# Two-layer cross attention on one core: the second layer's q and k projected in four 32-column tiles and laid out through DRAM, jobs dealt out anew over the blocks

## The diff under test

- `q2` and `k2`: the weights are no longer repeated. Each projection is eight matmuls in place of two: four quarters of 128 positions, each into its own 32 output rows of `spare`, for each of the two channel halves. ScalarE and VectorE make the two parts from 128x128, and two DMA steps, out to DRAM and back with a broadcast, lay them out as the rows that `s2` reads; `s2` waits for the second step (`spread_q2`, `spread_k2`; the latter is alike). `q2` moves to block 38 and the first `s2` to block 40.
- `q` and `k`: the rest of the split, a VectorE operation on PSUM, becomes a second ScalarE copy out of PSUM and a GpSimd subtraction; `q` and `k` have a buffer each.
- `v` and `v2` go from one ring job each to two `spare` jobs each; the transposes `t2` go from four `spare` jobs to two ring jobs; each `o2` job is cut over two blocks.
- `UNITS` and the table `AT` are dealt out anew; the VectorE steps `moments` and `x shift` are cut over two blocks each.

```diff
-UNITS = (2, 2, 1, 1, 2, 2, 1, 2, 1, 1, 2, 1, 2, 1, 1, 2, 1, 1, 2, 1, 1, 2)
+UNITS = (2, 1, 2, 1, 2, 1, 1, 1, 1, 1, 1, 2, 2, 1, 1, 2, 1, 1, 2, 2, 2, 2)
 assert len(UNITS) == BLOCKS and sum(UNITS) == STEPS
 
 
 AT = {
-    ("k", 0): -55, ("k", 1): -52, ("q", 0): -48, ("q", 1): -46, ("shift", 0): -10, ("shift", 1): 1, ("k2", 0): 24,
-    ("q2", 0): 37, ("s2", 0): 39, ("s2", 1): 41, ("s2", 2): 43, ("s2", 3): 44, ("t2", 0): 47, ("t2", 1): 48,
-    ("t2", 2): 49, ("t2", 3): 50, ("o2", 0): 51, ("o2", 1): 52,
-    ("v", 0): -9, ("v2", 0): 32,
+    ("k", 0): -55, ("k", 1): -51, ("q", 0): -49, ("q", 1): -47, ("shift", 0): -10, ("shift", 1): 2, ("v", 0): -9,
+    ("v", 1): -8, ("k2", 0): 23, ("v2", 0): 31, ("v2", 1): 32, ("q2", 0): 38, ("s2", 0): 40, ("s2", 1): 42,
+    ("s2", 2): 43, ("s2", 3): 44, ("t2", 0): 47, ("t2", 1): 48, ("o2", 0): 49, ("o2", 1): 51,
 
     "load q": -52, "load k": -59, "load maskrow 0": -32, "load maskrow 1": -21, "load v": -11, "load x": 22,
     "load ctx 1": 15, "mask": 24, "x sums 0": 26, "x sums 1": 27, "mean^2": 30, "sqrt": 32, "scale 0": 46,
     "result": 53,
 
-    "v^2": -8, "mask x 0": 25, "mask x 1": 25,
-
-    "invert": 25, "stats": 28, "moments": 29, "var": 31, "x scale": 34, "x shift": 35, "scale 1": 46,
-
-    "store k": -51, "store q": -45, "stack 0": -32, "stack 1": -18, "shift 0": -9, "shift 1": 2, "gather": 23,
-    "spread inv": 26,
+    "v^2": -5, "mask x 0": 25, "mask x 1": 25,
+
+    "invert": 25, "stats": 28, "mean": 28, "ex2": 29, "var": 31, "x scale": 34, "x shift": 35, "x mask": 36,
+    "scale 1": 46,
+
+    "store k": -50, "store q": -46, "stack 0": -32, "stack 1": -18, "shift 0": -9, "shift 1": 3, "gather": 23,
+    "spread inv": 26, "spread k2": 24, "spread q2": 38,
 }
-BIG = {AT[_kind, 0] % BLOCKS: (_kind, -(AT[_kind, 0] // BLOCKS), 0) for _kind in ("v", "v2")}
+BIG = {AT["t2", _n] % BLOCKS: ("t2", -(AT["t2", _n] // BLOCKS), _n) for _n in range(2)}
 FILLERS = {_when % BLOCKS: (*_job[:1], -(_when // BLOCKS), _job[1]) for _job, _when in AT.items()
-           if isinstance(_job, tuple) and _job[0] not in ("v", "v2")}
+           if isinstance(_job, tuple) and _job[0] != "t2"}
+
+O2_REST = {(_m + 1) % BLOCKS: (_off, _n) for _m, (_kind, _off, _n) in FILLERS.items() if _kind == "o2"}
+assert all(_m - 1 >= 0 and _m not in FILLERS for _m in O2_REST)
...
-            def project_T(dst, data, w, blocks):
-
-                for j, kb in enumerate(blocks):
+            def project_T(dst, data, w, n):
+
+                for j in range(2):
                     for c in range(CH):
-                        last = nc.tensor.matmul(dst[:, j // 2, (j % 2) * C:(j % 2) * C + C],
-                                                data[:, c, kb * P:kb * P + P], w[:, c, :],
+                        kb = 2 * n + j
+                        last = nc.tensor.matmul(dst[:, j * C:j * C + C], data[:, c, kb * P:kb * P + P], w[:, c, :],
                                                 start=(c == 0), stop=(c == CH - 1))
+                return last
+
+            def project_quarters(w, data):
+
+                for c in range(CH):
+                    for q in range(KB):
+                        last = nc.tensor.matmul(spare[D1 * q:D1 * q + D1, 0:P], w[:, c, :], data[:, c, q * P:q * P + P],
+                                                start=(c == 0), stop=(c == CH - 1))
+                return last
+
+            def out2(d, n, blocks):
+                for mb in blocks:
+                    last = nc.tensor.matmul(spare[:, :], values2[:, mb, n * P:n * P + P], probs2T[:, mb, :],
+                                            start=(mb == 0), stop=(mb == KB - 1))
                 return last
 
             def big(b, kind, off, n):
                 d = b + off
                 ps = claim(b, kind, off, n)
-                if kind == "v":
-                    pe.wait_ge(*ctxv_in.after(d, 16))
-                    last = project_T(ps, ctx_v, wv_sb, range(KB))
-                else:
-                    pe.wait_ge(*ctx1_in.after(d, 16))
-                    last = project_T(ps, ctx_v, w1v_sb, range(KB))
+                pe.wait_ge(*probs2_made.after(d, 2))
+                for j in range(2):
+                    for nb in range(KB):
+                        mb = 2 * n + j
+                        last = nc.tensor.transpose(ps[:, j, nb * P:nb * P + P], probs2[:, nb, mb * P:mb * P + P],
+                                                   ident[:, :])
                 last.then_inc(made[kind].sem, 1)
...
                 elif kind == "k2":
                     pe.wait_ge(*ctx1_in.after(d, 16))
-                    last = project(spare[:, :], w1k_sb, slice(0, P), ctx_v)
+                    last = project_quarters(w1k_sb, ctx_v)
                 elif kind == "q2":
                     pe.wait_ge(*x1_made.after(d, 2))
-                    last = project(spare[:, :], w1q_sb, slice(0, P), x1)
+                    last = project_quarters(w1q_sb, x1)
                 elif kind == "s2":
-                    pe.wait_ge(*q2_made.after(d, 1))
-                    pe.wait_ge(*k2_made.after(d, 1))
+                    pe.wait_ge(*q2_in.after(d, 32))
+                    pe.wait_ge(*k2_in.after(d, 16))
                     last = nc.tensor.matmul(spare[:, :], q2[:, n * P:n * P + P], k2[:, :], start=True, stop=True)
-                elif kind == "t2":
-                    pe.wait_ge(*probs2_made.after(d, 2))
-                    for nb in range(KB):
-                        last = nc.tensor.transpose(spare[:, nb * P:nb * P + P], probs2[:, nb, n * P:n * P + P],
-                                                   ident[:, :])
+                elif kind == "v":
+                    pe.wait_ge(*ctxv_in.after(d, 16))
+                    last = project_T(spare, ctx_v, wv_sb, n)
+                elif kind == "v2":
+                    pe.wait_ge(*ctx1_in.after(d, 16))
+                    last = project_T(spare, ctx_v, w1v_sb, n)
                 elif kind == "o2":
-                    pe.wait_ge(*probs2T_made.after(d, KB))
-                    pe.wait_ge(*v2_made.after(d, 1))
-                    for mb in range(KB):
-                        last = nc.tensor.matmul(spare[:, :], values2[:, mb, n * P:n * P + P], probs2T[:, mb, :],
-                                                start=(mb == 0), stop=(mb == KB - 1))
+                    pe.wait_ge(*probs2T_made.after(d, 2))
+                    pe.wait_ge(*v2_made.after(d, 2))
+                    out2(d, n, (0, 1))
+                    return
...
+            def spread_q2(d):
+
+                sp.wait_ge(*q2_made.after(d, 1))
+                sp.sem_inc(turns, 1)
+                sp.wait_ge(*q2_in.after(d, 0))
+                for part in range(PARTS):
+                    sp.dma_start(q2_dram[part].rearrange("d (q n) -> q d n", q=KB), q2_parts[:, part, :].bitcast(fp32))\
+                        .then_inc(q2_out.sem, 16)
+                sp.wait_ge(*q2_out.after(d, 32))
+                sp.sem_inc(turns, 1)
+                sp.wait_ge(*made["s2"].after(d, 0))
+                for part in range(PARTS):
+                    lo = 2 * D1 * part
+                    sp.dma_start(q2[lo:lo + 2 * D1, :].bitcast(fp32),
+                                 q2_dram[part].unsqueeze(0).to_broadcast([2, D1, T])).then_inc(q2_in.sem, 16)
...
-
-                    if n == 0:
-                        act.wait_ge(*parts_out[1].after(d, 32))
-                    else:
-                        act.wait_ge(*parts_out[0].after(d, 0))
-                nc.scalar.activation(split[:, half, 0, :], spare[:, :], ACT.Identity,
+                    act.wait_ge(*parts_out[n].after(d, 0))
+                nc.scalar.activation(splits[n][:, half, 0, :], spare[:, :], ACT.Identity,
                                      bias=bias[:, half:half + 1]).then_inc(part1[n].sem, 1)
+                nc.scalar.activation(splits[n][:, half, 1, :].bitcast(fp32), spare[:, :], ACT.Identity,
+                                     bias=bias[:, half:half + 1]).then_inc(whole_made[n].sem, 1)
...
                         elif kind == "q2":
                             act.wait_ge(*made["q2"].after(b + off, 1))
-                            act.wait_ge(*made["s2"].after(b + off - 1, KB))
-                            nc.scalar.activation(q2[:, :], spare[:, :], ACT.Identity, bias=b1q_sb[:, :])\
+                            act.wait_ge(*q2_out.after(b + off, 0))
+                            nc.scalar.activation(q2_parts[:, 0, :], spare[:, 0:P], ACT.Identity, bias=b1q_sb[:, :])\
                                 .then_inc(q2_hi.sem, 1)
 
...
+            def part_rest(n, d, half):
+
+                pool.wait_ge(*part1[n].after(d, half + 1))
+                pool.wait_ge(*whole_made[n].after(d, half + 1))
+                nc.gpsimd.tensor_tensor(out=splits[n][:, half, 1, :], in0=splits[n][:, half, 1, :].bitcast(fp32),
+                                        in1=splits[n][:, half, 0, :].bitcast(fp32), op=ALU.subtract)\
 ```

(123 more changed lines are left out.)

18 lines of the change are left out of this document (6 added, 12 removed).

## The program it belongs to

```python
# layer 0, for each batch element
q, k, v = Wq @ x + bq, Wk @ ctx + bk, Wv @ ctx + bv              # (256, 512), split into 16 heads of 16
attn = softmax(where(mask, q.T @ k / 4, -inf))                   # by head, 512 x 512
mean, ex2 = attn @ v, attn @ (v * v)
std = sqrt(relu(ex2 - mean * mean))
x = (instance_norm(x, mask) * std + mean) * mask
# layer 1
q, k, v = W1q @ x + b1q, W1k @ ctx + b1k, W1v @ ctx + b1v        # q and k: (32, 512); v: (256, 512)
out = v @ softmax(q.T @ k).T + x
```

## Where the time went without the edit

| | before |
|---|---|
| time, median of 3 (lowest to highest) | 1564.55 us (1564.14 to 1567.24) |
| the profiled execution: its time, its span | 1563.04 us, 1561.2 us |
| granted TensorE clock, mean | 0.954 |
| busy: PE (matmuls), PEld (weight loads) | 1379.6 us (88%), 517.8 us (33%) |
| busy: DVE, ACT, POOL | 960.0 us (61%), 880.9 us (56%), 85.5 us (5%) |
| DMA | 183.37 MB, mean 117 GB/s |
| chain that ended last, by engine | PE 49%, DVE 16%, ACT 15%, issue 10% |

### Its profile

One profiled execution on the slowest core, in us unless ns is written; L12 is line 12 of the kernel. 1 busy time (PEld: TensorE's weight loads), 2 busy tenths in 40 slices (PEclk: granted clock), 3 DMA queues, 4 the chain that ended last, 5 costly groups with the idle time before them and its releaser, 6 DMA issues.

```text
span 1561.2 us, 18799 instructions
## 1 busy us (share of the span) xinstructions
PE 1379.6 (88%) x5600; PEld 517.8 (33%) x5600; DVE 960.0 (61%) x1142; ACT 880.9 (56%) x1233; POOL 85.5 (5%) x60
## 2 busy tenths in 40 slices
PE   4679899999999999999999999999999988989865
PEld 1233233333333343333334333333334333323222
DVE  4476666576676757666666657666666666653231
ACT  1016666656665656656575655657575665657632
POOL 3000000000000000000000000000000000000000
PEclk7579999999999999999999999999999999989986
DMA  3857364556556264556636355555636444512120
GB/s 132 169 114 132 138 132 135 117 136 141 121 132 144 100 133 128 130 120 134 143 109 134 125 120 140 123 120 145 142 102 124 138 103 82 114 39 76 41 75 13
DMA packets 111405, 183.37 MB, mean 117 GB/s; under 512 B 19040, under 2 KB 24688, under 8 KB 111232
## 3 DMA queue, kind: packets, MB, share of 16 engines
q1 hardware_dynamic: 82432, 130.90, 37.4%
q10 hardware_dynamic: 28928, 51.91, 11.3%
HBM read 121.91 MB, written 60.85 MB: 117 GB/s over the span
## 4 chain that ended last, share of the span: by engine, by line
PE 49%; DVE 16%; ACT 15%; issue 10%; ACTq 1%; DMA 1%; DVEq 1%; SPq 0%
PE att L534 18%; DVE row_max L857 11%; PE spare L491 7%; PE ring L443 7%; ACT probs L575 7%; PE ring L505 5%; PE ring L521 4%; PE spare L436 4%; DVE x L906 2%; ACT L725 1%; PE spare L481 1%; ACT probs L700 1%; DVE stats L939 1%; DVE k L847 1%; PE spare L485 1%
## 5 line engine op out<-in xcount | busy, mean ns | idle before, releaser
L857 DVE TENSOR_REDUCE row_max<-ring 128x2 f32<-128x1024 f32 x512 | 607.2, 1218 | 147.5 <-PE ring L521 143.0
L575 ACT ACTIVATE probs<-ring 128x1024 f32<-128x1024 f32 x512 | 508.5, 1023 | 188.2 <-PE ring L505 183.6
L534 PE MATMUL att<-probs,values 128*33 128x512 f32 x2048 | 519.7, 613 | 8.4 <-ACT raw L661 6.9
L505 PE MATMUL ring<-q_stack,k_stack 51*128 51x512 f32 x1024 | 232.2, 453 | 51.8 <-DVE row_max L857 50.4
L521 PE MATMUL ring<-k_stack,q_stack 49*128 49x512 f32 x1024 | 233.2, 455 | 35.0 <-ACT probs L575 22.5
L534 PEld LDWEIGHTS att<-probs,values 128*33 128x33 f32 x2048 | 91.4, 111 | 232.2 <-issue 213.1
L521 PEld LDWEIGHTS ring<-k_stack,q_stack 49*128 49x128 f32 x1024 | 99.0, 191 | 172.3 <-ACT probs L575 91.7
L505 PEld LDWEIGHTS ring<-q_stack,k_stack 51*128 51x128 f32 x1024 | 96.0, 186 | 180.4 <-DVE row_max L857 97.9
L491 PE MATMUL spare<-probs2T,values 128*128 128x512 f32 x256 | 123.0, 625 | 3.9 <-DVE x L943 2.4
L632 ACT ACTIVATE probs<-spare,stats 128x512 f32<-128x512 f32 x64 | 44.2, 691 | 92.9 <-DVE stats L939 92.8
L436 PE MATMUL spare<-ctx_k,wk_sb 128*128 128x512 f32 x128 | 72.4, 693 | 21.5 <-DVE split L802 10.3
(11 more groups left out here) (67 smaller groups left out, 973.0 us busy)
## 6 DMA issues: line engine op xcount, KB each, us to landing
q_stack<-parts_q SPq DMA_DIRECT2D x192, 128.0 KB, 5.1
k_stack<-parts_k SPq DMA_DIRECT2D x192, 128.0 KB, 7.6
moments_dram<-raw SPq DMA_DIRECT2D x256, 66.0 KB
xs<-x_dram ACTq DMA_DIRECT2D x32, 512.0 KB, 3.7
parts_k<-split SPq DMA_DIRECT2D x32, 512.0 KB, 3.8
parts_q<-split SPq DMA_DIRECT2D x32, 512.0 KB, 3.1
ctx_v<-ctx_dram ACTq DMA_DIRECT2D x32, 512.0 KB, 3.5
ctx_k<-ctx_dram ACTq DMA_DIRECT2D x16, 512.0 KB, 11.2
```

The source lines that it names most:

```text
L505: last = nc.tensor.matmul(ps[:, a, :], k_stack[p][rows, h, kb * P:kb * P + P], q_stack[p][rows, h, :], start=True, stop=True)
L534: last = nc.tensor.matmul(att[STRIP * a:STRIP * a + COLS, :], values[p][:, kb, HALF * a + h, :], probs[h % 2][:, kb, a, :], start=(kb == 0 ...
L575: nc.scalar.activation(probs[h % 2][:, kb, :, :], slot("st", b, t), ACT.Exp, scale=SCALE).then_inc(exp_done.sem, 1)
L857: nc.vector.reduce_max(row_max[:, t // 16, :, t % 16], slot("mx", d, t), axis=AX.X).then_inc(max_done.sem, 2)
```

## On the chip

Change in run time: +17.7%.

The changed kernel took 1841.15 us (median of 4, 1836.43 to 1847.0) against 1564.35 us: a ratio of 1.1767, 95% interval 1.1721 to 1.1813. It is 277 us slower.

The account below looks back on a forecast made before the run. The prediction took TensorE to bound the kernel, its matmuls busy for 88% of the span. From 1564.5 us it took 38 for projections and 30 for waits, added 10 for the DRAM trip: about 1507 us, in 1480 to 1545.

Parts of the forecast that it names:

- The projections in quarters: q2 and k2 projections on TensorE: 0.8 us each in place of 1.98, twice in 16 elements, 38 us saved.
- The waits for VectorE: TensorE's waits for row maxima (50.4 us), ahead of k projections (10.3 us) and at transposes: 30 us gone.
- The trip through DRAM: DRAM write and read after the projections: about a block and a half to hide in, 10 us charged.
- The rival that the forecast named: DRAM trip of about 11 us outlasts its window by 5 to 7 us per element: about 1595 us; slower, 0.11.

## Review

### Why the prediction was wrong

The forecast was 1507 us, faster; the kernel took 1841.15 us, against 1564.35 us before. The main cause: the two trips of q2 and k2 through DRAM, which the forecast charged with 10 us. TensorE waited 200.0 us ahead of the `o2` matmuls and 154.7 us ahead of the score matmuls `s2`, where it had waited 3.9 and 6.4 us. With the trips undone and all else of the change kept, these waits were 47.8 and 6.4 us, 300.5 us less, and the kernel took 1546.9 us, against 1568.8 us for the kernel before on the same chip (one run of each).

- The projections in quarters: right, and more than forecast. One was put at 0.8 us in place of 1.98 us; it took 0.64 us. Their busy time fell from 66.2 to 21.4 us, 45 us where 38 were forecast. Column tiles run beside each other here with four as with two: sixteen instructions of 128 columns took 0.64 us, where four such transposes over the full width had taken 0.65 us.
- The waits for VectorE: right where they were looked for, but most of the gain was lost elsewhere. The forecast took 30 us of short waits as gone. With the trips undone, TensorE's idle time ahead of scores and maxima was 34.1 us, where it had been 86.8 us. But it was 47.8 us ahead of `o2`, where VectorE waits for the inverses (the reciprocals of layer 0's softmax sums, which also go through DRAM), and 38.1 us ahead of the transposes `t2`, for ScalarE, where it had been 22.9 us. TensorE's idle time in all fell from 181.6 to 170.2 us, 11 us. Whether the second ScalarE copy or the new deal of jobs makes the transposes wait was not tried.
- The trip through DRAM: this is the step that failed, "with about a block and a half to hide in. I charge 10 us for it". It failed in three ways.
  - Only q2's trip has a block and a half to hide in, and only such a trip was weighed. k2 isn't needed for some 17 blocks, so its trip looked free; but SyncE works through one list in order and stands still for the trip, and behind it stand the shift's trip (the row maxima, written to DRAM and read back) and the inverses'. The read of the inverses went out 21.3 us behind the read of layer 0's results in place of 11.0, VectorE waited 226.0 us for the inverses in place of 12.3, and TensorE 197.7 us for VectorE. k2's trip moved six blocks back in the list, and nothing else, gave 1676.8 us (one run), 164 us less, and a wait of 57.0 us ahead of `o2`.
  - The trip was sized by the times that other transfers took, and not by its shape or its place. A read with a broadcast of outermost size 2 ran at the width of two engines, 13.1% of the sixteen, for some 6 us, and what stands behind it in the queue comes late (the shift's write: 6.3 us). As plain row copies of the same bytes the shift's write took 1.7 us and the kernel 1710.39 us. The write was sized by the 1.5 us that the inverses' 32 KB take. The same view of the kernel before also holds the shift's write, 32 KB too, at 6.7 us (`shift<-neg_max SPq DMA_DIRECT2D x13, 32.0 KB, 6.7`), and k2's write took 7.9 us from its issue to that of its read.
  - q2's write was taken to start when q2 is ready. In the iteration shown it went out 3.3 us later, behind the shift's write, for which SyncE waited 10.4 us.
- The rival that the forecast named, a trip of 11 us that outlasts its window by 5 to 7 us, 1595 us in all, was the right mechanism for q2 (q2 was made at 777.1 and `s2` ran at 793.00: 15.9 us, a wait of 10.4) and was given too small a chance; it said nothing of k2.
- The granted clock adds to each wait. In the stretch of the wait ahead of `o2`, when TensorE is nearly idle, it is 0.67, in the 24 us before it 1.00. The first four instructions of `o2` behind the wait take 3.78 us, at a granted clock of 0.50, where the next four take 1.98: they run at 1.2 GHz and not at 2.4. Over the span the same `o2` and attention matmuls are busy for 694.1 us where it had been 642.7, 51 us more, which takes up what the projections save.

With row copies and k2's trip late together the kernel took 1591.05 us, so these two causes hold 250 of the 277 us. The part of q2's trip that is left (70 us ahead of `s2`) is put down to its place behind the shift's trip, which a timeline shows but no run took away: the attempt to do so moved the stack loads (layer 0's q and k, read back from DRAM) right behind q2's read and took 1890.3 us.

### What to carry to other kernels

A DRAM round trip can cost its issuing queue twice, as it did here: as time in which that list stands still, and as traffic that later transfers queue behind. So look not only at who needs its result, but at what stands behind it in the list and which engine waits for that. Size a DMA by its access pattern and its place as well as by its bytes: write a replication as plain copies with the rows outermost (here 32 or 64 of them, in place of a 2). And when an engine that is not busy is named as the releaser, ask what it waited for itself.

### What the runs showed of the hardware

- A read with a broadcast of outermost size 2 moved 0.22 MB in 4.5 us at 48 GB/s, at the width of two DMA engines; in the same kernel the DMA moved up to 402 GB/s while k's parts were stored.
- A write of 64 packets issued behind that read moved 56 of them at once and the last 8 some 4.6 us later, when the read ended. Behind the same read as plain row copies all 64 moved within half a us.
- With the stack loads issued 2.6 us behind q2's read, `s2` ran 13.0 us after the read's issue in place of 8.5.
- Eight fp32 matmuls of 128 columns into four tiles of 32 output rows take 0.64 us, where two of 512 columns over the full width take 1.98 us.
